# The last other block of x loaded by SyncE behind the sixth weights, splits placed anew, own centring reordered

## The chip, the cores and the metric

The kernel runs on one Trainium2 chip, as the same program on 8 cores with different data and no exchange between them. The metric is the device time in microseconds of the slowest core, the median of the runs. The profile comes from one execution, seen on its slowest core (core 7), with span and clock of all eight beside it.

## The reference, cut to what matters

```python
def reference(x, Wq, Wk, Wv, Wo, w_gate, w_up, w_down):   # x: 2 x 2048 x 512
    xn = _layernorm(x)                                    # over the last axis, no weights
    qf, kf = xn @ Wq.T, xn @ Wk.T                         # rank 64
    scores = einsum('hr,bir,bjr->bhij', ones, qf, kf)     # the same for all 16 heads
    attn = softmax(scores)
    s = (attn @ (xn @ Wv.T)) @ Wo.T
    g = silu((silu(xn @ w_gate.T) * (xn @ w_up.T)) @ w_down.T)
    return x + s * g                                      # hidden size of the FFN: 2048
```

The lines are shortened from the original; shapes stand in comments.

## The kernel before, in words

Each core computes 512 tokens ("own") of one batch and sees all 2048 of that batch. The tokens stand in 16 tiles of 128; tiles 0 to 3 are its own, and the other twelve form three other blocks of 512. All matrix products keep single precision by splitting each operand into a high part (ScalarE copies it, `_hi`) and a rest (VectorE subtracts, `_lo`), and by multiplying high with high, low with high and high with low (`SPLIT`), three matmuls of 512 columns for each 128x128 block.

The stages on TensorE, in its program order:

- Wv and Wo are folded into one 512x512 matrix (`fold_first`, `fold_split`), which is copied out and stored to DRAM.
- The own tiles are normalised by hand: VectorE takes statistics (line 787) and aggregates them (line 955), GpSimd subtracts the mean from tiles 0 to 2 (line 336, `CENTRED_BY_POOL = 3`), VectorE from tile 3 (line 805), and TensorE transposes the four tiles (line 427). VectorE's small instructions that depend on each other wait on semaphores, as `aggregate` does for the statistics of its own tile.
- The feed-forward network runs as a loop over 16 chunks c of 128 hidden units: gate(c) (12 matmuls, line 384), up(c) (12, line 519) and down(c-1) (12, line 384). gate(c) waits for the split gate weights of its chunk and for `gate_scaled` of chunk c-1; up(c) waits for `mul_done` of chunk c-1.
- Beside the chunks other work is slipped in: the key products of the other blocks (`make_keys`, 8 matmuls, line 447), the scores (line 466), and at the end exponentials and splits for attention. The table `BESIDE`, filled by `put(stage, indices, places)`, says at which part (GATE, UP, DOWN, REST) of which chunk each engine runs the piece of a stage that belongs to it. So one line of the table moves work on ScalarE, VectorE and TensorE alike, and each engine executes what stands there in that order.
- Attention (`attend`, line 566, 192 matmuls) and the output product follow. The first of them waits for `mul_done` of all chunks.

Loads. SyncE issues nearly all DMAs in one written order, each with its wait ahead of it on SyncE. For chunk c these are the gate and up weights (`load_gu(c)`, line 271, 512 KB, double buffered, it waits for up(c-2)) and then the down weights (`load_down(c)`, line 275, 256 KB, it waits for down(c-2)). As the wait of `load_down(c-1)` stands ahead of `load_gu(c)`, the weights of chunk 4 are issued only after down(1). Behind the weights of chunks 1 to 3 comes 1 MB of the other tokens each (`load_x` of SyncE, line 281, rows of 2 KB). The transposed other blocks (`xr_whole`, 1 MB each, 8 KB for a partition) come from SyncE for blocks 1 and 2 (lines 296 and 298); for block 3 ScalarE issues the DMA (line 633) at part (3, GATE), after `keys_done` 1. `split_x` 8 to 11 split that block, and `make_keys(3)` needs all four.

Of the kernel before, what the change touches and what calls it, by code (L numbers as in the profile page):

```python
# [35 lines left out]
KD = DIM // P  # L36
TT = N // P
BLOCKS = SEQ // N
# [5 lines left out]
NEWTON_STEPS = 3  # L44
QUAD, QUADS = 32, 4
WARM_UP = 8
CENTRED_BY_POOL = 3
HIGH_FIRST = (9, 11, 12, 13, 14,)
LOW_FIRST = (9, 11, 13, 14,)
GATE, UP, DOWN, REST = range(4)  # L50
# [6 lines left out]
def put(stage, indices, *places):  # L57

    each = -(-len(indices) // len(places))
    for n, i in enumerate(indices):  # L60
        BESIDE[places[n // each]].append((stage, i))
# [1 line left out]

put("stats", range(TT, TILES), (0, DOWN), (1, REST), (2, UP), (3, UP), (4, GATE), (5, UP))
put("own_split", [0], (1, REST))
put("load_x", [3], (3, GATE))
put("store_fold", range(2, KD), (0, GATE))
put("sum_wk", [0], (1, GATE))
put("split_x", range(KD), (0, REST), (1, GATE))
# [4 lines left out]
put("split_x", range(KD, 2 * KD), (2, REST), (3, GATE))  # L74
put("keys", [2], (3, DOWN))
put("keys_split", [2], (4, UP))
put("split_x", range(2 * KD, 3 * KD), (4, DOWN), (4, REST))
put("keys", [3], (5, UP))
put("keys_split", [3], (5, UP))
put("guess", [1], (5, DOWN))  # L80
put("scores", range(TILES), (6, UP), (6, DOWN), (7, GATE), (7, UP), (7, DOWN), (8, GATE), (8, UP), (8, DOWN))
put("find_max", [0], (8, REST))
put("shift", range(TILES), (9, UP), (9, REST), (10, UP), (10, DOWN), (11, UP), (12, UP), (13, UP), (14, UP))
EXP_AT = 12
EXP_BESIDE = 4
put("exp", range(EXP_BESIDE), (EXP_AT, REST))
put("split_p", range(EXP_BESIDE), (EXP_AT + 1, REST), (EXP_AT + 2, REST))
XN_BESIDE = 8
put("split_xn", range(XN_BESIDE), (7, GATE), (8, GATE), (9, REST), (10, GATE), (10, DOWN), (11, GATE), (12, REST), (14, DOWN))


def build_program():
# [6 lines left out]
    xt = given("xt", [BLOCKS - 1, P, KD, N])  # L99
# [7 lines left out]
    with ExitStack() as ctx:  # L107
# [23 lines left out]
        xr_whole, xr_lo, xr_hi = zip(*[split_in_place(f"xr{u}", [P, KD, N], before) for u in range(2)])  # L131
# [94 lines left out]
        keys_done, keys_hi, keys_lo = sem("keys_done"), sem("keys_hi"), sem("keys_lo")  # L226
        own_done, own_hi, own_lo = sem("own_done"), sem("own_hi"), sem("own_lo")
        xr_loaded = [sem(f"xr_loaded{u}") for u in range(2)]
# [37 lines left out]
        @block.sync  # L266
        def _(sp):
            def load_gu(c):

                wait(sp, up_done, c - 1)  # L270
                sp.dma_start(gu_whole[c % 2][:], wgu[c]).then_inc(gu_loaded[c % 2], 16)

            def load_down(c):
                wait(sp, down_done, c - 1)
                sp.dma_start(down_whole[c % 2][:], wdown[c]).then_inc(down_loaded[c % 2], 16)

            def load_wvo(j):
                sp.dma_start(fold_whole[:, j], wvo[j]).then_inc(wvo_loaded[j], 16)  # L278

            def load_x(n):  # L280
                sp.dma_start(xn_whole[:, tiles_of(n), :], x[tiles_of(n)].rearrange("t p d -> p t d")
                             ).then_inc(x_loaded[TT + n - 1], 16)

            for i, half in enumerate(HALVES):
                sp.dma_start(fold_whole[:, 0, WO, half], wvo[0, :, WO, half]).then_inc(wo_first_loaded[i], 16)  # L285
            for j in range(1, KD):
                load_wvo(j)
            for t in range(TT):
                sp.dma_start(xn_whole[:, t, :], x[t]).then_inc(x_loaded[t], 16)
            for part in (GATE, UP):  # L290
                sp.dma_start(gu_whole[0][:, part], wgu[0, :, part]).then_inc(gu_first_loaded[part], 16)
            sp.dma_start(wqk_whole[:], wqk).then_inc(wqk_loaded, 16)
            load_down(0)
            load_gu(1)
            load_x(1)
            sp.dma_start(xr_whole[1][:], xt[0]).then_inc(xr_loaded[1], 16)
            load_down(1)
            sp.dma_start(xr_whole[0][:], xt[1]).then_inc(xr_loaded[0], 16)

            for c in range(2, HC):  # L300
                load_gu(c)
                if c < BLOCKS:
                    load_x(c)
                if c == 2:
                    sp.wait_ge(fold_copied, KD)
                    sp.dma_start(fold_dram, fold_out[:]).then_inc(fold_stored, 16)
                load_down(c)

            sp.wait_ge(down_done, HC)
            sp.dma_start(vo_whole[:], fold_dram).then_inc(vo_loaded, 16)  # L310
            sp.dma_start(x_res[:], x[tiles_of(0)].rearrange("t p d -> p t d")).then_inc(res_loaded, 16)
            for i, (t, cols) in enumerate(OUT_PARTS):
                sp.wait_ge(out_ready, i + 1)
                sp.dma_start(out[t][:, cols], x_res[:, t, cols]).then_inc(out_stored, 16)
            sp.wait_ge(out_stored, 16 * len(OUT_PARTS))

        @block.gpsimd
        def _(pool):
# [50 lines left out]

            for t in range(CENTRED_BY_POOL):  # L370
                centre(t)
# [239 lines left out]
        def _(act):  # L611
# [15 lines left out]
                act.wait_ge(xt_done, k + 1)  # L627
                copy(xt_own[:, HI, k, :], ps[:, TURN_BANKS[k], :]).then_inc(xt_hi, 1)

            def load_x(n):  # L630

                act.wait_ge(keys_done, n - 2)
                act.dma_start(xr_whole[n % 2][:], xt[n - 1]).then_inc(xr_loaded[n % 2], 16)

            def split_x(i):
                n, k = divmod(i, KD)
                n += 1
# [53 lines left out]
            def store_fold(k):  # L691
                act.wait_ge(fold_done, k + 1)
                copy(fold_out[:, k, :], ps[:, k, :]).then_inc(fold_copied, 1)

            stages = {"load_x": load_x, "split_x": split_x, "centre_wk": centre_wk, "store_fold": store_fold,
                      "keys": make_keys, "keys_split": split_keys, "own_split": split_own, "scores": scores,
                      "exp": exponentials, "split_p": split_p, "split_xn": split_xn}

# [62 lines left out]
        def _(dve):  # L761
            links = [0]

            def rest(dst, whole, first):

                return nc.vector.tensor_tensor(dst, whole, first.bitcast(F32), ALU.subtract)  # L766
# [15 lines left out]
            def statistics(t):  # L782
                if t < TT:
                    dve.wait_ge(x_loaded[t], 16)
                elif t % TT == 0:
                    dve.wait_ge(x_loaded[TT + t // TT - 1], 16)
                nc.vector.bn_stats(stats[:, t, :], xn_whole[:, t, :]).then_inc(stats_ready, 1)
# [150 lines left out]
            def split_xn(j):  # L938
# [4 lines left out]
                else:  # L943
# [4 lines left out]
            stages = {"stats": statistics, "sum_wk": sum_wk, "centre_wk": centre_wk, "guess": lambda _: guess(), "own_split": split_own, "split_x": split_x,  # L948
                      "keys": make_keys, "keys_split": split_keys, "own": make_own, "scores": scores, "find_max": find_max, "shift": shift,
                      "split_p": split_p, "split_xn": split_xn}  # L950
# [12 lines left out]
            for j in range(1, KD):  # L963
                if j < KD - 1:
                    dve.wait_ge(wvo_loaded[j], 16)
                    nc.vector.tensor_copy(fold_hi[:, j, WV], fold_whole[:, j, WV]).then_inc(wv_hi_ready, 1)
                    dve.wait_ge(wv_hi_ready, j + 2)
                else:
                    dve.wait_ge(last_wv_hi, 1)
                rest(fold_lo[:, j, WV], fold_whole[:, j, WV], fold_hi[:, j, WV]).then_inc(wv_lo, 1)  # L970
                dve.wait_ge(wo_hi_ready, j + 2)
                rest(fold_lo[:, j, WO], fold_whole[:, j, WO], fold_hi[:, j, WO]).then_inc(wo_lo, 1)
            for t in range(TT):
                statistics(t)
                aggregate(t)
                if t >= CENTRED_BY_POOL:
                    centre(t)
# [88 lines left out]
```

## Time and profile before

| what | value |
|---|---|
| median of 3 runs | 232.29 us (232.13 to 247.64) |
| profiled execution, own time | 231.57 us |
| its span, slowest core (7) | 230.0 us |
| spans of the eight cores | 226.4 to 230.0 us |
| TensorE busy, core 7 | 221.3 us |
| VectorE, ScalarE, GpSimd busy | 166.2, 117.7, 11.4 us |
| HBM read and written | 24.38 MB, 2.10 MB |

The span runs from the first to the last instruction of a core; the execution's own time is 1.57 us longer than the span of core 7. Busy times are those of one core. A chunk's block of 12 matmuls takes 2.72 us where nothing interrupts it.

### The profile page before, as it was taken

The page shows a single profiled execution, that of the slowest core. Times are in us where ns is not written, and L with a number is a line of the kernel's source. Part 1 is how long each engine was busy: PE and PEld are TensorE (multiplying, and loading weights), DVE is VectorE, ACT ScalarE, POOL GpSimd, SP SyncE. Part 2 cuts the span into 40 slices and gives each one's busy share as a digit, 9 for nine tenths or more (in the row PEclk, how much of TensorE's full clock was granted, in tenths as well). Part 3 has the DMA queues.
Part 4 walks back from the last instruction along what each step waited for, and adds up shares of the span by engine and source line. Part 5 has one row for each costly group of instructions (what it writes and reads, how often), then busy time and mean ns, then how long its engine had stood idle before and what let it go on. Part 6 is the DMA issues. An engine that isn't in the chain of part 4 may idle for free.

```text
span 230.0 us, 3488 instructions; the slowest of 8 cores (226.4 to 230.0 us)
## 1 busy us (share of the span) xinstructions
PE 221.3 (96%) x990; PEld 182.7 (79%) x990; DVE 166.2 (72%) x300; ACT 117.7 (51%) x201; POOL 11.4 (5%) x35
## 2 busy tenths in 40 slices
PE   6899999999699999999999999999999999999994
PEld 6786888887588888888888788888878888888884
DVE  1588897695778679686998994479940799983255
ACT  3138936471464536666444553775535999802200
POOL 1027000000000034000000000000000000000000
PEclk9999999999899999999999999999999999999999
DMA  4999996927304032221303403421102800000013
GB/s 138 236 315 329 332 276 261 284 76 269 137 1 140 0 137 58 81 69 72 135 5 136 137 16 123 141 83 55 46 0 64 303 1 0 0 3 0 0 46 137
DMA packets 10050, 26.69 MB, mean 116 GB/s; under 512 B 944, under 2 KB 1712, under 8 KB 9392
## 3 DMA queue, kind: packets, MB, share of 16 engines
q1 hardware_dynamic: 9600, 25.17, 34.0%
q10 hardware_dynamic: 432, 1.31, 1.7%
q8 instruction: 8, 0.13, 0.2%
q14 instruction: 10, 0.08, 0.2%
HBM read 24.38 MB, written 2.10 MB: 115 GB/s over the span
## 4 chain that ended last, share of the span: by engine, by line
PE 85%; DMA 9%; DVE 2%; POOL 1%; issue 1%; SPq 1%; ACT 1%; DVEq 0%; ACTq 0%; POOLq 0%
PE ps L384 41%; PE ps L566 19%; PE ps L519 18%; DMA fold_whole<-wvo 4%; DMA gu_whole<-wgu 4%; PE ps L466 3%; PE ps L447 2%; PE ps L482 1%; POOL xn_whole L336 1%; DVE fold_lo L766 1%; PE ps L427 0%; SPq L278 0%; SPq L285 0%; DVE gu_lo L766 0%; PE ps L415 0%
## 5 line engine op out<-in xcount | busy, mean ns | idle before, releaser
L384 PE MATMUL ps<-xt_own,gu_hi 128*128 128x512 f32 x120 | 38.1, 399 | 2.1 <-DVE gu_lo L766 2.0
L519 PE MATMUL ps<-xt_own,gu_hi 128*128 128x512 f32 x128 | 39.7, 392 | 0.0
L766 DVE TENSOR_TENSOR gu_lo<-gu_whole,gu_hi 128x512 fp32r<-128x512 f32 x32 | 21.9, 684 | 18.5 <-ACT gu_hi L613 18.5
L384 PEld LDWEIGHTS ps<-xt_own,gu_hi 128*128 128x128 f32 x120 | 22.8, 192 | 7.6 <-issue 2.9
L731 ACT ACTIVATE silu<-silu 128x512 f32<-128x512 f32 x16 | 10.1, 632 | 35.7 <-DVE silu L822 35.7
L519 PEld LDWEIGHTS ps<-xt_own,gu_hi 128*128 128x128 f32 x128 | 24.2, 190 | 5.1
L613 ACT ACTIVATE gu_hi<-gu_whole 128x512 fp32r<-128x512 f32 x32 | 19.5, 622 | 13.5 <-DMA gu_whole<-wgu 13.5
L566 PE MATMUL ps<-p_hi,xn_hi 128*128 128x512 f32 x64 | 25.0, 390 | 0.3 <-issue 0.3
L519 PE MATMUL ps<-xt_own,gu_lo 128*128 128x512 f32 x64 | 24.9, 389 | 0.0
L384 PE MATMUL ps<-down_hi,gated_hi 128*128 128x512 f32 x64 | 24.9, 389 | 0.0
L566 PE MATMUL ps<-p_lo,xn_hi 128*128 128x512 f32 x64 | 24.9, 389 | 0.0
L566 PE MATMUL ps<-p_hi,xn_lo 128*128 128x512 f32 x64 | 24.9, 389 | 0.0
L384 PE MATMUL ps<-down_hi,gated_lo 128*128 128x512 f32 x64 | 24.9, 389 | 0.0
L384 PE MATMUL ps<-down_lo,gated_hi 128*128 128x512 f32 x64 | 24.9, 389 | 0.0
L384 PE MATMUL ps<-xt_own,gu_lo 128*128 128x512 f32 x60 | 24.0, 401 | 0.0
L933 DVE TENSOR_TENSOR p_sum<-p_sum,p_whole 128x512 f32<-128x512 f32 x15 | 10.3, 684 | 9.2 <-ACT p_whole L672 9.2
L566 PEld LDWEIGHTS ps<-p_hi,xn_hi 128*128 128x128 f32 x64 | 12.0, 188 | 3.2 <-issue 0.7
L519 PEld LDWEIGHTS ps<-xt_own,gu_lo 128*128 128x128 f32 x64 | 12.1, 189 | 2.6
L384 PEld LDWEIGHTS ps<-down_hi,gated_hi 128*128 128x128 f32 x64 | 12.0, 188 | 2.6
L384 PEld LDWEIGHTS ps<-down_hi,gated_lo 128*128 128x128 f32 x64 | 12.0, 188 | 2.5
L566 PEld LDWEIGHTS ps<-p_lo,xn_hi 128*128 128x128 f32 x64 | 12.0, 188 | 2.5
L384 PEld LDWEIGHTS ps<-down_lo,gated_hi 128*128 128x128 f32 x64 | 12.0, 188 | 2.5
(135 smaller groups left out, 391.3 us busy)
## 6 DMA issues: line engine op xcount, KB each, us to landing
gu_whole<-wgu SPq DMA_DIRECT2D x15, 512.0 KB, 4.3
down_whole<-wdown SPq DMA_DIRECT2D x16, 256.0 KB, 2.6
xn_whole<-x SPq DMA_DIRECT2D x3, 1024.0 KB, 9.9
xr_whole<-xt SPq DMA_DIRECT2D x2, 1024.0 KB, 18.2
fold_whole<-wvo SPq DMA_DIRECT2D x3, 512.0 KB, 9.2
xn_whole<-x SPq DMA_DIRECT2D x4, 256.0 KB, 10.3
fold_scratch<-fold_out SPq DMA_DIRECT2D x1, 1024.0 KB, 11.8
xr_whole<-xt ACTq DMA_DIRECT2D x1, 1024.0 KB, 8.4
```

What stands on the lines that cost most here:

```text
L336: nc.gpsimd.tensor_tensor(xn_whole[:, t, :], xn_whole[:, t, :], mv[:, t, 0:1].broadcast_to([P, DIM]), ALU.subtract).then_inc(centred_pool, 1)
L384: ins = mm(dst, stat(a), mov(b), start=(first and i == 0), stop=(last and i == 2))
L447: last = mm(ps[:, B_SIDE, :], wkk[:, k, :], (xr_hi, xr_lo)[b][n % 2][:, k, :], start=(k == 0 and b == HI), stop=(k == KD - 1 and b == LO))
L466: last = mm(ps[:, B_SIDE + j % 2, :], keys[:, j * P:(j + 1) * P], qs[:, h, :], start=(h == HI), stop=(h == LO))
L482: return mm(ps[:, GATE_BANK[0], :], (gu_hi, gu_lo)[a][0][:, 0, k, :], xt_own[:, b, k, :], start=first, stop=last)
L519: last = mm(ps[:, UP_BANK[c], :], (gu_hi, gu_lo)[a][c % 2][:, 1, k, :], xt_own[:, b, k, :], start=(k == 0 and i == 0), stop=(k == KD - 1 a ...
L566: last = mm(ps[:, B_AX + k, :], xn[a][:, j, k * P:(k + 1) * P], p[b][:, j, :], start=(j == 0 and i == 0), stop=(j == TILES - 1 and i == 2))
L613: return nc.scalar.activation(dst, src, ACT.Copy)
L731: nc.scalar.activation(silu[:, c % 2, :], silu[:, c % 2, :], ACT.Silu).then_inc(silu_done, 1)
L766: return nc.vector.tensor_tensor(dst, whole, first.bitcast(F32), ALU.subtract)
L933: nc.vector.tensor_tensor(p_sum[:], p_sum[:], p_whole[:, j, :], ALU.add).then_inc(summed, 1)
```

## The change

Four edits, all of them in order and place; the arithmetic is the same.

1. The load of the third other block of x leaves ScalarE's program and stands in SyncE's, directly behind the gate and up weights of chunk 5 (`XR_BEHIND = 5`, the sixth).
2. `CENTRED_BY_POOL` goes from 3 to 2: VectorE now centres tiles 2 and 3.
3. VectorE's own statistics run one tile ahead of the aggregations.
4. Table entries: `split_x` 10 and 11 from (4, REST) to (4, DOWN); `keys_split` 3 from (5, UP) to (5, DOWN); `split_xn` 3 from (10, GATE) to (10, REST), 4 from (10, DOWN) to (11, GATE), 5 from (11, GATE) to (11, REST), 7 from (14, DOWN) to (13, GATE). Index 6 stays.

```diff
-CENTRED_BY_POOL = 3
+CENTRED_BY_POOL = 2
...
-put("load_x", [3], (3, GATE))
...
-put("split_x", range(2 * KD, 3 * KD), (4, DOWN), (4, REST))
+put("split_x", range(2 * KD, 3 * KD), (4, DOWN), (4, DOWN))
...
-put("keys_split", [3], (5, UP))
+put("keys_split", [3], (5, DOWN))
...
+XR_BEHIND = 5
...
-put("split_xn", range(XN_BESIDE), (7, GATE), (8, GATE), (9, REST), (10, GATE), (10, DOWN), (11, GATE), (12, REST), (14, DOWN))
+put("split_xn", range(XN_BESIDE), (7, GATE), (8, GATE), (9, REST), (10, REST), (11, GATE), (11, REST), (12, REST), (13, GATE))
...
                 if c < BLOCKS:
                     load_x(c)
+                if c == XR_BEHIND:
+                    sp.wait_ge(keys_done, 1)
+                    sp.dma_start(xr_whole[1][:], xt[BLOCKS - 2]).then_inc(xr_loaded[1], 16)
...
-            def load_x(n):
-
-                act.wait_ge(keys_done, n - 2)
-                act.dma_start(xr_whole[n % 2][:], xt[n - 1]).then_inc(xr_loaded[n % 2], 16)
...
+            statistics(0)
             for t in range(TT):
-                statistics(t)
+                if t + 1 < TT:
+                    statistics(t + 1)
                 aggregate(t)
                 if t >= CENTRED_BY_POOL:
                     centre(t)
```

SyncE's program from the weights of chunk 3 to those of chunk 6, before (`gu` are gate and up weights, `down` down weights, the digit is the buffer):

```order
L271 DMA gu1_whole<-wgu 128x1024
L281 DMA xn_whole<-x 128x4x512
L275 DMA down1_whole<-wdown 128x512
L271 DMA gu0_whole<-wgu 128x1024
L275 DMA down0_whole<-wdown 128x512
L271 DMA gu1_whole<-wgu 128x1024
L275 DMA down1_whole<-wdown 128x512
L271 DMA gu0_whole<-wgu 128x1024
```

And now:

```order
L271 DMA gu1_whole<-wgu 128x1024
L281 DMA xn_whole<-x 128x4x512
L275 DMA down1_whole<-wdown 128x512
L271 DMA gu0_whole<-wgu 128x1024
L275 DMA down0_whole<-wdown 128x512
L271 DMA gu1_whole<-wgu 128x1024
L306 DMA xr1_whole<-xt 128x2048
L275 DMA down1_whole<-wdown 128x512
L271 DMA gu0_whole<-wgu 128x1024
```

The 1 MB load stands between the gate and up weights of chunk 5 and the down weights of chunk 5; in the program before it is not on this engine at all.

VectorE's program at the own tiles, before (`stats`, then `mv` is the aggregation; the tensor-scalar instruction is the centring):

```order
L787 BN_STATS stats<-xn_whole 128x6
L955 BN_AGGR mv<-stats 128x2
L787 BN_STATS stats<-xn_whole 128x6
L955 BN_AGGR mv<-stats 128x2
L787 BN_STATS stats<-xn_whole 128x6
L955 BN_AGGR mv<-stats 128x2
L787 BN_STATS stats<-xn_whole 128x6
L955 BN_AGGR mv<-stats 128x2
L805 TENSOR_SCALAR xn_whole<-xn_whole,mv 128x512
L810 RECIPROCAL rstd<-std 128x4
```

And now:

```order
L785 BN_STATS stats<-xn_whole 128x6 x2
L953 BN_AGGR mv<-stats 128x2
L785 BN_STATS stats<-xn_whole 128x6
L953 BN_AGGR mv<-stats 128x2
L785 BN_STATS stats<-xn_whole 128x6
L953 BN_AGGR mv<-stats 128x2
L803 TENSOR_SCALAR xn_whole<-xn_whole,mv 128x512
L953 BN_AGGR mv<-stats 128x2
L803 TENSOR_SCALAR xn_whole<-xn_whole,mv 128x512
L808 RECIPROCAL rstd<-std 128x4
```

One centring more stands on VectorE, ahead of the last aggregation, and every aggregation has another instruction between itself and its own statistics.

VectorE's program at the end of chunk 12 and in chunk 13, before (`gated` is the product of gate and up, `silu` the scaled gate, `p_whole` the scores that are shifted):

```order
L766 TENSOR_TENSOR gated0_lo<-gated0_whole,gated0_hi 128x512
L944 SCALAR_TENSOR_TENSOR xn_lo<-xn_whole,mv,xn_hi 128x512
L766 TENSOR_TENSOR gu0_lo<-gu0_whole,gu0_hi 128x512
L822 TENSOR_TENSOR silu<-ps,rstd_row 128x512
L923 TENSOR_TENSOR p_whole<-p_whole,max_row 128x512 x2
L1001 TENSOR_TENSOR gated1_whole<-ps,silu 128x512
```

And now:

```order
L764 TENSOR_TENSOR gated0_lo<-gated0_whole,gated0_hi 128x512
L942 SCALAR_TENSOR_TENSOR xn_lo<-xn_whole,mv,xn_hi 128x512
L764 TENSOR_TENSOR gu0_lo<-gu0_whole,gu0_hi 128x512
L942 SCALAR_TENSOR_TENSOR xn_lo<-xn_whole,mv,xn_hi 128x512
L820 TENSOR_TENSOR silu<-ps,rstd_row 128x512
L921 TENSOR_TENSOR p_whole<-p_whole,max_row 128x512 x2
L1001 TENSOR_TENSOR gated1_whole<-ps,silu 128x512
```

A second `xn_lo` stands ahead of the scaled gate of chunk 13; before, it came in chunk 14.

## Rows read from the trace of the kernel before

**Rows 1.** Page, busy time: TensorE's busy us, share of the span, instructions.

```profile
PE 221.3 (96%) x990; PEld 182.7 (79%) x990; DVE 166.2 (72%) x300; ACT 117.7 (51%) x201; POOL 11.4 (5%) x35
```

**Rows 2.** Cores: span and mean granted TensorE clock.

```profile
core 4: 228.3 us, clock 1.000
...
core 6: 226.4 us, clock 0.999
core 7: 230.0 us, clock 0.993
```

**Rows 3.** Chain that ended last, core 7, in order of time: start us, us, what.

```profile
48.20 9.73 DMA gu_whole<-wgu
...
59.69 4.37 PE ps L384 x12
64.06 2.95 PE ps L519 x12
67.01 5.44 PE ps L384 x24
...
127.75 0.12 issue
127.87 3.00 PE ps L384 x12
...
155.38 2.72 PE ps L519 x12
...
168.97 0.34 issue
```

**Rows 4.** Timeline of TensorE, core 7, at gate(4): start, us, [idle before <-releaser].

```profile
59.69 0.70 PE L384 MATMUL ps<-xt_own,gu_hi 128*128 128x512 f32 x2 [2.01 <-DVE gu_lo L766]
```

**Rows 5.** Windows, core 7: busy times, then granted clock, DMA share, GB/s.

```profile
60.00:65.00 5.00, 5.00 (x16) 3.98 (x15) 5.00 (x10) 0.80 (x2) 0.00 (x0) 0.66 0.35 137
```

**Rows 6.** Waits of TensorE, core 4: us in total, times, longest.

```profile
PE ps L384 <- DVE gu_lo L766: 2.3, 1, 2.3
```

**Rows 7.** DMA issues of chunks 3, 4, 5 and xr, core 7: start, us to landing.

```profile
L271 SPq DMA_DIRECT2D gu_whole<-wgu x1: 382/382/382, 38.2 to 38.2; - x1
...
DMA to landing us min/median/max: 7.1/7.1/7.1
...
L271 SPq DMA_DIRECT2D gu_whole<-wgu x1: 1349/1349/1349, 48.2 to 48.2; - x1
...
DMA to landing us min/median/max: 9.7/9.7/9.7
...
L271 SPq DMA_DIRECT2D gu_whole<-wgu x1: 382/382/382, 58.2 to 58.2; - x1
...
DMA to landing us min/median/max: 4.3/4.3/4.3
...
L633 ACTq DMA_DIRECT2D xr_whole<-xt x1: 339/339/339, 49.1 to 49.1; - x1
...
DMA to landing us min/median/max: 8.4/8.4/8.4
```

**Rows 8.** Timeline of VectorE, GpSimd and TensorE, core 7, at the own tiles.

```profile
17.59 0.69 DVE L787 BATCH_NORM_STATS2 stats<-xn_whole 128x6 f32<-128x512 f32 x1
18.39 0.18 DVE L955 BATCH_NORM_AGGREGATE mv<-stats 128x2 f32<-128x6 f32 x1
18.69 0.66 DVE L805 TENSOR_SCALAR xn_whole<-xn_whole,mv 128x512 f32<-128x512 f32 x1
...
16.03 3.04 POOL L336 TENSOR_TENSOR xn_whole<-xn_whole,mv 128x512 f32<-128x512 f32 x3 [14.10 <-DVE mv L955]
...
19.21 1.07 PE L427 MATMUL ps<-ident,xn_whole 128*128 128x128 f32 x8 [0.37 <-POOL xn_whole L336]
```

**Rows 9.** Timeline of VectorE, core 7, at the product and the xn split of chunks 13, 14.

```profile
153.90 0.69 DVE L1001 TENSOR_TENSOR gated_whole<-ps,silu 128x512 f32<-128x512 f32 x1 [0.97 <-ACT silu L731]
...
162.78 0.74 DVE L944 SCALAR_TENSOR_TENSOR xn_lo<-xn_whole,mv,xn_hi 128x512 fp32r<-128x512 f32 x1
```

More of the change, by code:

```diff
@@ L693, in store_fold @@
                 copy(fold_out[:, k, :], ps[:, k, :]).then_inc(fold_copied, 1)
-            stages = {"load_x": load_x, "split_x": split_x, "centre_wk": centre_wk, "store_fold": store_fold,
+            stages = {"split_x": split_x, "centre_wk": centre_wk, "store_fold": store_fold,
                       "keys": make_keys, "keys_split": split_keys, "own_split": split_own, "scores": scores,
```

## The prediction

> **What bounds the kernel now.** I read the busy times first: TensorE is busy 221.3 of 230.0 us on the slowest core, so a change can only win where TensorE stands still or runs below its full clock [rows 1]. The spans of the cores come next: 226.4 us on core 6 and 230.0 on core 7, with the same program and nearly the same clock elsewhere [rows 2]. Something of 3 to 4 us happens on core 7 and not on core 6. The chain that ended last says where. From 48.20 it runs for 9.73 us through the DMA that brings gate and up weights; then come the splits, and TensorE starts gate(4) at 59.69 [rows 3]. TensorE's timeline has the wait: 2.01 us until `gu_lo` [rows 4]. Without it gate(4) would start at 57.68. Behind the wait the granted clock falls from its 2.4 GHz level: it averages 0.66 between 60 and 65 us, so part of that stretch is at 1.2 GHz [rows 5]. The 12 matmuls of gate(4) take 4.37 us and the 12 of up(4) 2.95, where 24 undisturbed ones take 5.44 [rows 3]. That is 7.32 - 5.44 = 1.88 us more. Core 4 waits 2.3 us at the same place [rows 6] and keeps a clock of 1.000 with a span of 228.3 [rows 2], so the fall of the clock doesn't follow from the length of the wait alone.
>
> Why are these weights late? The DMA issues tell: the weights of chunk 4, issued at 48.2, take 9.7 us; the 1 MB of `xr` issued by ScalarE at 49.1 takes 8.4 and lands at the same moment, 57.5 to 57.9. The weights of chunk 5, with no 1 MB load beside them, take 4.3 us; those of chunk 3, with 1 MB of x issued behind them by the same engine, take 7.1 [rows 7].
>
> **The change part by part, on core 7, against the profiled execution's 231.57 us.**
>
> *Load moved, chunk 4.* With `xr` gone from there, the weights of chunk 4 should take some 4.3 us, at most the 7.1 of chunk 3. Landing at 57.9 and first matmul at 59.69 are 1.8 us apart, so they must land by 55.9, that is 7.7 us after 48.2. Both values are inside. The wait and the slow stretch go: -2.01 - 1.88 = -3.89 us.
>
> *Load moved, chunk 5.* The weights of chunk 5 now have the 1 MB behind them on SyncE. They are issued at 58.2. Their deadline is tighter than that of chunk 4, as chunks 2 and 3 each hold a key product and chunk 4 holds none. gate(4), up(4) and down(3) take 3 x 2.72 = 8.16 us from 57.68, so gate(5) is due at 65.84, and the weights must land by 65.84 - 1.8 = 64.0: they have 5.8 us. The lower end is the 4.3 of rows 7 (no wait), the nearest row is chunk 3's 7.1 (1.3 us wait), the upper end is 9.7 (3.9 us wait). On the other cores there are shorter ones than core 7's 7.1, and the new load comes in 8 KB pieces where x came in 2 KB ones; I take 6.5 us. That is a wait of 0.7, and 0.3 for the restart: a block of 12 after a small pause took 3.00 instead of 2.72 [rows 3]. +1.0 us.
>
> The Trainium skill ("DMA: Bandwidth & Descriptors", section "Queues, rings and completion order") says that SyncE and ScalarE each own one ring on each of the same 16 DMA engines, that an engine takes turns between rings, and that within one ring descriptors are consumed in order. By that the 8.4 and 9.7 us of rows 7 are two rings sharing, and in one ring the weights would keep their lead. The 7.1 us of chunk 3 agrees only in part: it is between sharing and being alone.
>
> *`xr` itself, the new wait.* It is issued at about 58.6 and takes 8.4 us, as before, so it lands near 67.0. ScalarE now waits for it in (4, DOWN), with `gated_hi` of chunk 4 and then the scaling of chunk 5 queued behind; VectorE likewise. Four splits on two engines take about 3.2 us to the last one (0.6 to 0.7 us each, as the VectorE instructions of that size in [rows 8, 9], with ScalarE one ahead of VectorE), so key product 3 can start at 70.2. TensorE gets there after gate(5) and three quarters of up(5): 65.84 + 2.72 + 2.04 = 70.6, later still if gate(5) waited. `gated_lo` of chunk 4 is needed only at down(4), after 73. Cost 0; if `xr` takes 9.7 us, 0.9 us without a wait at gate(5). On SyncE the down weights of chunk 5 and all later ones stand behind an issue of 0.4 us whose own wait (key product 1) is long over: 0.
>
> *Own tiles.* TensorE waits 0.37 us for GpSimd's third centring and then transposes tiles 2 and 3 from 19.21 on, 8 transposes in 1.07 us [rows 8]. Now VectorE does tile 2. Statistics end at 18.28, aggregation starts at 18.39: each of the four aggregations waits about 0.1 to 0.2 us for its own statistics, and three or four of these gaps go, while one centring of about 0.6 us comes. VectorE is as late with tile 3 as before, 19.35. Tile 2 is ready near 18.5, and tile 3's transposes start at 19.5 instead of 19.65. -0.15 us, with ends of -0.4 (the whole wait) and +0.3 (VectorE's gaps stay).
>
> *Table, chunk 10.* The 0.12 us of issue and the long first block, 3.00, at 127.75 are gate(11) waiting for its split weights, which stand on VectorE behind the scaled gate of chunk 10 and two `xn_lo` ahead of that. One of the two goes. -0.12 - 0.28 = -0.4; ends 0 and -0.4.
>
> *Table, chunks 13 to 15.* A 0.74 us `xn_lo` now stands ahead of the scaled gate of chunk 13, and ScalarE's function and VectorE's product follow in a chain: the product ends at 153.90 + 0.69 = 154.59 now [rows 9], then at about 155.3. up(14) starts at 155.38 and needs it [rows 3]; with a wake-up of 0.25 us it waits 0.2 and restarts for 0.28: +0.5. The same `xn_lo` is gone from chunk 14, so VectorE's last product comes no later than before, and the 0.34 us before attention [rows 3] shrinks by what TensorE lost. Net +0.1, ends -0.6 and +0.5. The moved `keys_split` and `split_x` are covered by VectorE's idle time: 0.
>
> *Sum:* -3.89 + 1.0 - 0.15 - 0.4 + 0.1 = -3.34, from 231.57 to 228.2 us. Core 6, which has no wait at gate(4), stands at 226.4 + 1.57 = 228.0 already and loses at most tenths, so another core takes over at nearly the same value. The runs that count stand at 232.13 and 232.29, 0.6 to 0.7 above the profiled one; I carry 0.4 of that: **228.6 us**. A difference within 2% (4.6 us) is about what a measurement of this kernel can't tell from no change.
>
> **The rivals.**
> *The new load is hidden altogether:* chunk 5's weights land within 5.8 us on all cores, as 4.3 allows. Then the +1.0 goes: 227.2, carried to 227.6. Against it stands the 7.1 of chunk 3.
> *The wait moves and the clock falls there too:* core 7 lost 1.88 us after 2.01 us of waiting, core 4 nothing after 2.3. With 1.2 us of wait at gate(5) and that 1.88: 227.2 + 3.1 = 230.3, carried to 230.7.
> *The new load shares instead of following, slower than before:* chunk 5's weights take the 9.7 us that chunk 4's took beside `xr`, against 5.8: a wait of 3.9 and the 1.88 of slow clock, 227.2 + 5.8 = 233.0 against 231.57, carried to 233.4. The place is gate(5); it decides from a latency of about 8.3 us on. For it: chunk 5 has 2 us less room than chunk 4. Against it: 7.1 us behind one engine.
> The Trainium skill ("DMA: Bandwidth & Descriptors", section "Issuing engines are not separate DMA queues") speaks for this one: transfers of different issuers run on the same 16 DMA engines and interleave, and another issuer saves only issue time.
> *It does nothing:* chunk 4's weights are late for another reason, as other cores' traffic, and stay over 7.7 us: 231.5 to 232. Against it: the 4.3 us of chunk 5 ten us later.
>
> **How the numbers follow.** Forecast 0.48, hidden 0.24, clock falls 0.13, shared and slower 0.08, nothing 0.07. Low end: hidden, with the good ends of the small terms, 227.0. High end: the falling clock and a little over, 231.3; above it lie the last two cases and a bit. Faster by over 2% means below 227.6: half of the hidden case and some luck of the forecast, 0.18. Slower by over 2% would need over 236.9, which no case reaches: 0.02. The rest is 0.80.
>
> **What would show it.** Right: gate(4) starts near 57.5 without a wait; clock 1.00 between 60 and 65; chunk 5's weights land 5 to 7 us after issue, gate(5) waits 0 to 1.3; key product 3 waits less than 0.5; tile 2's transposes wait for VectorE, not GpSimd; no gap before gate(11), a small one before up(14). Wrong: a wait at gate(4) as before, a wait of over 2 us at gate(5), a clock below 1 around 66 to 71, or a wait of over 1 us at key product 3.

## The result, and the profile after

The kernel with the change takes 228.25, 229.08 and 229.16 us in the undisturbed executions, the kernel before 232.13, 232.29 and 232.50 us. The ratio is 0.985, with a 95% interval from 0.981 to 0.989. (Two more executions of the new kernel, of 259.9 and 247.1 us, with four cores at a granted clock of 0.82 and two at 0.88, and one of the kernel before, of 247.6 us, are left out of the comparison.) The forecast was 228.6 us; the middle value is 229.1.

The cores come first, as in [rows 2]. This is the view of all cores of the new kernel: span and mean granted TensorE clock.

```profile
core 0: 225.1 us, clock 1.000
...
core 3: 226.6 us, clock 1.000
...
core 6: 225.4 us, clock 0.998
core 7: 227.6 us, clock 1.000
```

All eight lie between 225.1 and 227.6 us, where they lay between 226.4 and 230.0, and no core has a clock of 0.993 any more. The profiled execution takes 229.08 us by its own time, 2.5 less than before, and the span of core 7 is 2.5 us shorter. This is the page's line of busy times:

```profile
PE 220.1 (97%) x990; PEld 181.4 (80%) x990; DVE 166.9 (73%) x301; ACT 117.7 (52%) x201; POOL 10.5 (5%) x34
```

The work is that of [rows 1], with one centring gone from GpSimd to VectorE. Where was the time won? This is the chain that ended last on core 7 (start us, us, what), around the moved load:

```profile
57.62 0.38 SPq L271
58.09 9.16 DMA xr_whole<-xt
67.34 0.64 ACT xr_hi L616
...
69.88 0.70 DVE xr_lo L764
70.58 0.14 issue
70.72 2.08 PE ps L450 x8
```

The weights of chunk 4 no longer stand in the chain. Now the load of `xr` does, from SyncE. The DMA issues of core 7 say the same: the weights of chunks 4 and 5, then `xr`, each with its start and its time to landing.

```profile
L271 SPq DMA_DIRECT2D gu_whole<-wgu x1: 426/426/426, 47.6 to 47.6; - x1
...
DMA to landing us min/median/max: 4.1/4.1/4.1
...
L271 SPq DMA_DIRECT2D gu_whole<-wgu x1: 383/383/383, 57.6 to 57.6; - x1
...
DMA to landing us min/median/max: 5.9/5.9/5.9
...
L306 SPq DMA_DIRECT2D xr_whole<-xt x1: 381/381/381, 58.1 to 58.1; - x1
...
DMA to landing us min/median/max: 9.2/9.2/9.2
```

Chunk 4's weights take 4.1 us instead of 9.7 [rows 7] (4.1 to 5.6 on the eight cores), chunk 5's 5.9 (3.6 to 6.3), and `xr` 9.2 (7.7 to 9.3). The windows of core 7 (busy times by engine, granted clock, DMA share, GB/s) show the stretch of [rows 5] at its full clock level:

```profile
60.00:65.00 5.00, 5.00 (x24) 4.04 (x22) 2.54 (x5) 2.02 (x4) 0.00 (x0) 1.00 0.97 224
```

TensorE's timeline has the waits that there are now on core 7 between the own tiles and attention (start, us, instruction, idle time before it and its releaser):

```profile
65.29 0.70 PE L387 MATMUL ps<-xt_own,gu_hi 128*128 128x512 f32 x2
...
70.72 0.47 PE L450 MATMUL ps<-xr_hi,wkk 128*128 128x512 f32 x1 [0.38 <-DVE xr_lo L764]
...
132.80 0.70 PE L387 MATMUL ps<-xt_own,gu_hi 128*128 128x512 f32 x2 [0.37 <-DVE silu L820]
...
150.06 0.70 PE L387 MATMUL ps<-xt_own,gu_hi 128*128 128x512 f32 x2 [0.67 <-DVE silu L820]
```

The single wait of 2.01 us has gone [rows 4]: gate(4) starts with no gap before it.

```profile
56.96 0.62 PE L387 MATMUL ps<-xt_own,gu_hi 128*128 128x512 f32 x2
```

gate(5) starts at 65.29 with hardly a gap, and there are three small waits: at key product 3, at gate(12) and at gate(14). The last two, for the scaled gate of the chunk before, were not on core 7 at all, and together with the longer blocks behind them they cost more than anything else that the change added. The chain shows how gate(14) is reached:

```profile
133.31 5.67 DMA gu_whole<-wgu
...
139.60 0.63 ACT silu L729
...
141.61 0.69 DVE gated_whole L1001
...
143.09 1.28 ACT L670
...
146.58 0.62 ACT xn_hi L682
147.30 0.48 DVE xn_lo L942
147.78 0.19 issue
147.97 0.42 DVE gu_lo L764
...
149.23 0.69 DVE silu L820
149.92 0.14 issue
150.06 2.98 PE ps L387 x12
153.04 3.05 PE ps L522 x12
```

It begins with a late load of weights (chunk 13), runs through ScalarE's table load and exponentials, and ends on VectorE, where two `xn_lo` stand ahead of `silu`; the second of them is the one that the table moved. The two blocks behind the wait take 2.98 and 3.05 us instead of 2.72.

### The profile page after: what moved, and what is told of

It is laid out like the page before. It is cut to its first block, busy times and chain, and to the rows that moved or that the text cites. A ratio compares the mean times of both kernels' runs of the same rounds, so it can differ in the third digit from the quotient of the medians.

```text
span 227.6 us, 3488 instructions; the slowest of 8 cores (225.1 to 227.6 us)
## 1 busy us (share of the span) xinstructions
PE 220.1 (97%) x990; PEld 181.4 (80%) x990; DVE 166.9 (73%) x301; ACT 117.7 (52%) x201; POOL 10.5 (5%) x34
## 4 chain that ended last, share of the span: by engine, by line
PE 80%; DMA 10%; issue 3%; DVE 3%; ACT 2%; SPq 1%; DVEq 0%; ACTq 0%
PE ps L387 35%; PE ps L569 19%; PE ps L522 15%; DMA xr_whole<-xt 4%; PE ps L418 4%; PE ps L469 3%; DMA fold_whole<-wvo 3%; PE ps L450 3%; DMA gu_whole<-wgu 2%; PE ps L485 1%; DVE xr_lo L764 1%; PE ps L430 1%; ACT L670 1%; ACT p_whole L670 1%; SPq L285 0%
## 5 line engine op out<-in xcount | busy, mean ns | idle before, releaser
L522 PE MATMUL ps<-xt_own,gu_hi 128*128 128x512 f32 x128 | 39.6, 390 | 0.0
L387 PE MATMUL ps<-xt_own,gu_hi 128*128 128x512 f32 x120 | 37.3, 392 | 1.1 <-DVE silu L820 1.0
L522 PEld LDWEIGHTS ps<-xt_own,gu_hi 128*128 128x128 f32 x128 | 23.9, 188 | 5.3 <-issue 0.4
L387 PEld LDWEIGHTS ps<-xt_own,gu_hi 128*128 128x128 f32 x120 | 22.2, 188 | 6.7 <-issue 2.2
L522 PE MATMUL ps<-xt_own,gu_lo 128*128 128x512 f32 x64 | 25.0, 390 | 0.0
L387 PE MATMUL ps<-xt_own,gu_lo 128*128 128x512 f32 x60 | 23.4, 390 | 0.0
L569 PEld LDWEIGHTS ps<-p_hi,xn_lo 128*128 128x128 f32 x64 | 12.0, 188 | 2.5
## 6 DMA issues: line engine op xcount, KB each, us to landing
xn_whole<-x SPq DMA_DIRECT2D x3, 1024.0 KB, 10.8
```

Source lines behind the costliest of these rows:

```text
L387: ins = mm(dst, stat(a), mov(b), start=(first and i == 0), stop=(last and i == 2))
L522: last = mm(ps[:, UP_BANK[c], :], (gu_hi, gu_lo)[a][c % 2][:, 1, k, :], xt_own[:, b, k, :], start=(k == 0 and i == 0), stop=(k == KD - 1 a ...
L569: last = mm(ps[:, B_AX + k, :], xn[a][:, j, k * P:(k + 1) * P], p[b][:, j, :], start=(j == 0 and i == 0), stop=(j == TILES - 1 and i == 2))
```

## The experiments

The runs were timed on three more chips, each with the kernel before beside it: a1 to a4 on the first, b1, b2, b4 and c1 on the second, b3, c2, d1 and d2 on the third. None of these gave TensorE the full clock throughout: the mean granted clock was about 0.95 on all cores on the first, 0.98 on cores 0 to 3 and 0.90 on 4 to 7 on the second, 0.97 and 0.925 on the third. So no single part of the change was timed at a clock of 1.00. For the second and third chips no ratio is formed; the waits and latencies, read core by core, carry the argument there.

### One ring or two: where xr is issued

a3 is the new kernel with the load given back to ScalarE, at nearly the moment at which SyncE issues it:

```diff
-                if c == XR_BEHIND:
-                    sp.wait_ge(keys_done, 1)
-                    sp.dma_start(xr_whole[1][:], xt[BLOCKS - 2]).then_inc(xr_loaded[1], 16)
+put("load_x", [3], (4, GATE))
```

> The whole change, but xr is issued by ScalarE at the start of chunk 4, within a microsecond of when SyncE issues it in the change. Only the issuing engine differs. Theory of two sharing rings: chunk 5's weights take 8 to 10 us instead of 3.6 to 6.3, gate(5) waits 2 to 4 us, the clock may fall, the kernel is slower than before by 0.5 to 2 us (ratio 1.002 to 1.010). Rival (only the time of the issue matters, not the ring): 4 to 6.5 us, ratio as the whole change, 0.985.

Measured: 238.09 us against 236.34 for the kernel before, ratio 1.009 (1.005 to 1.013). gate(5) waits 0.37, 2.59, 1.26, 2.79, 2.54, 0.88 and 1.45 us on cores 0, 1, 2, 3, 4, 5 and 7. This is core 3: the two issues with their times to landing, and then TensorE's timeline.

```profile
L633 ACTq DMA_DIRECT2D xr_whole<-xt x1: 334/334/334, 60.3 to 60.3; - x1
...
DMA to landing us min/median/max: 7.3/7.3/7.3
...
L271 SPq DMA_DIRECT2D gu_whole<-wgu x1: 382/382/382, 61.2 to 61.2; - x1
...
DMA to landing us min/median/max: 8.7/8.7/8.7
```

```profile
71.61 0.70 PE L384 MATMUL ps<-xt_own,gu_hi 128*128 128x512 f32 x2 [2.79 <-DVE gu_lo L766]
```

From ScalarE, `xr` makes the weights of chunk 5 land after 6.1 to 8.9 us (8 to 10 were expected); behind them on SyncE it leaves them at 3.6 to 6.3, and at 3.5 to 6.4 in a1 below, on the same chip as a3. In a3 the load is issued 0.8 us ahead of the weights. That this is not the point is shown by the kernel before, where it was issued 0.4 to 0.9 us behind them and they took 7.9 to 10.0 (9.7 on core 7 [rows 7]), and by a4. a4 is the kernel before with only the load moved, behind the weights of chunk 4, the very ones that it delayed:

```diff
-put("load_x", [3], (3, GATE))
+XR_BEHIND = 4
```

> The kernel before with xr issued by SyncE behind the weights of chunk 4, at nearly the moment at which ScalarE issued it. Only the issuing engine differs from before. Theory of two rings: chunk 4's weights take 4 to 7 us, under the 7.7 us that they have, so no wait at gate(4), none at gate(5), ratio 0.982 to 0.988. Rival (the time of the issue is what counts): 8 to 10 us and the wait as before, ratio 1.00.

Measured: 235.81, ratio 0.9966 (0.9937 to 0.9994). The weights of chunk 4 take 3.5 to 5.7 us, and no core waits over 0.1 us at gate(4), gate(5) or key product 3. The gain of 1.2% or more that was expected did not come with it. Counted from the issue of the weights, the load stands where it stood in the kernel before, within half a microsecond; only its issuer differs, and 7.9 to 10.0 us become 3.5 to 5.7. The same holds on the third chip: 3.4 to 6.9 us in d2, with the load in this place, against 6.3 to 9.1 in b3, which leaves it to ScalarE. The DMA issues of core 1 of a4, the slowest of them:

```profile
L271 SPq DMA_DIRECT2D gu_whole<-wgu x1: 382/382/382, 51.8 to 51.8; - x1
...
DMA to landing us min/median/max: 5.7/5.7/5.7
...
L306 SPq DMA_DIRECT2D xr_whole<-xt x1: 381/381/381, 52.2 to 52.2; - x1
...
DMA to landing us min/median/max: 7.7/7.7/7.7
```

The load behind one SyncE issue neither takes the 512 KB ahead of it back to 8 us nor is late itself. So the rival "shares instead of following" falls for one issuer, and something like it holds for two. The Trainium skill ("DMA: Bandwidth & Descriptors", section "Queues, rings and completion order") says that within one ring descriptors are consumed in order and that an engine takes turns between rings. The latencies of a3, a4 and the kernel before agree with both halves.

a2 is the other half of the change, the new kernel with the load where it was, on ScalarE at (3, GATE); against a3 it differs in one line:

```diff
-put("load_x", [3], (4, GATE))
+put("load_x", [3], (3, GATE))
```

> The whole change, but xr is again issued by ScalarE in chunk 3 as before. Theory: the wait of about 2 us at gate(4) is back on some cores, chunk 4's weights take 8 to 10 us, ratio 0.995 to 1.003. Rival (own tiles and table matter): ratio 0.985 to 0.992.

Measured: 235.39, ratio 0.9945 (0.9918 to 0.9972). The weights of chunk 4 take 6.4 to 9.0 us again, but gate(4) waits only 0.52 us on core 1 and 0.16 on core 2. On this chip the wait that the change is made against hardly exists, with the load where it always was. The ratio lies just below the 0.995 to 1.003 of the theory and above the rival's 0.992, and it is the lowest of the four runs here: everything in the change but the load's place gained half a per cent, which no run on this chip takes apart.

### The load alone, and what the table adds

a1 is the kernel before with the load behind the weights of chunk 5 and nothing else; d1 adds two table entries to it:

```diff
-put("split_x", range(2 * KD, 3 * KD), (4, DOWN), (4, REST))
+put("split_x", range(2 * KD, 3 * KD), (4, DOWN), (4, DOWN))
...
-put("keys_split", [3], (5, UP))
+put("keys_split", [3], (5, DOWN))
```

> The kernel before with edit 1 alone: the 1 MB of xr issued by SyncE behind the weights of chunk 5. Theory (the load beside chunk 4's weights was the cost): gate(4) waits less than 0.3 us on every core, chunk 4's weights land within 6 us, the slowest core loses 2.5 to 3.5 us, ratio 0.983 to 0.989. Rival (the other edits bring the gain): under 1 us, ratio above 0.995. If the late xn split of the change costs what its trace shows before gate(14), this kernel is even 0.3 to 0.7 us faster than the whole change.

> The kernel before with the load moved behind the weights of chunk 5, the splits 10 and 11 of xr in (4, DOWN) and keys_split 3 in (5, DOWN); own tiles and xn splits as before. Theory: splits 10 and 11 in (4, REST) stood behind gated_hi and the scaling of chunk 5, and that is why the load alone (a1) made key product 3 wait up to 1.76 us. With these entries the wait is at most 0.6 us on every core, and the time is 0.5 to 1.5 us below that of a1 relative to before, so a ratio of 0.985 to 0.992 at a clock of 1.00, 0.994 to 1.001 near 0.95. Rival (the wait is xr landing late, whatever the table says): key product 3 waits over 1 us on some core, ratio within 0.003 of a1's 1.0066 where the clock is near 0.95.

Measured: a1 238.04, ratio 1.0066 (1.0020 to 1.0111), slower than before, where a gain of 2.5 to 3.5 us was expected. The latencies came as expected, with 3.4 to 5.4 us for chunk 4's weights and no wait at gate(4), but on this chip there was little to win there (a2), and gate(5) waits 0.46 us on core 1. Key product 3 waits 1.76 us on core 6, 1.58 on core 3 and up to 0.56 on three more. d1: 240.06 against 239.94 on the third chip, and key product 3 waits on core 0 for 0.66 us, just over the expected limit of 0.6, and on core 1 for 0.09. VectorE's timeline shows what the table does, first core 6 of a1, then core 0 of d1:

```profile
73.22 1.29 DVE L764 TENSOR_TENSOR xr_lo<-xr_whole,xr_hi 128x512 fp32r<-128x512 f32 x2 [1.91 <-ACT xr_hi L616]
74.43 0.69 DVE L764 TENSOR_TENSOR gated_lo<-gated_whole,gated_hi 128x512 fp32r<-128x512 f32 x1
75.03 1.29 DVE L764 TENSOR_TENSOR xr_lo<-xr_whole,xr_hi 128x512 fp32r<-128x512 f32 x2
```

```profile
70.94 2.50 DVE L764 TENSOR_TENSOR xr_lo<-xr_whole,xr_hi 128x512 fp32r<-128x512 f32 x4 [0.66 <-ACT xr_hi L616]
```

In a1 `gated_lo` stands between the pairs. From landing to key product 3 it takes 4.1 us on each of the five cores of a1 that wait, 3.5 on core 0 of d1, and 3.5 on the waiting cores of the changed kernel. So the table entry is worth 0.6 to 0.7 us. The rest of a1's 1.76 is the load itself, which took 10.8 us on core 6 and 10.4 on core 3, against 9.1 on core 0 of d1. Both theories have a share; mine, that the table explains it all, was too strong.

### The xn splits: gate(12) and gate(14)

Four variants. b1 is the change with split 7 back in (14, DOWN). b2 is the change with `XR_BEHIND = 4`. b4 has both, and `LOW_FIRST` without chunk 11. d2 is b2 with the whole row of `split_xn` as before. The last line here is d2's; in b1 and b4 only its last place goes back.

```diff
-XR_BEHIND = 5
+XR_BEHIND = 4
...
-LOW_FIRST = (9, 11, 13, 14,)
+LOW_FIRST = (9, 13, 14,)
...
-put("split_xn", range(XN_BESIDE), (7, GATE), (8, GATE), (9, REST), (10, REST), (11, GATE), (11, REST), (12, REST), (13, GATE))
+put("split_xn", range(XN_BESIDE), (7, GATE), (8, GATE), (9, REST), (10, GATE), (10, DOWN), (11, GATE), (12, REST), (14, DOWN))
```

> The whole change with the xn split 7 back at (14, DOWN). Theory: the wait for the scaled gate of chunk 13 ahead of gate(14), 0.67 us on core 7 of the change, shrinks by 0.66 us (under 0.2 us on every core at a clock of 1.00), and a wait of 0.3 to 0.7 us ahead of attention returns, so 0.3 to 0.7 us are won at most, ratio against the change 0.997 to 1.000. Rival (the late weights of chunk 13 alone cause it): the wait at gate(14) stays over 0.4 us.

> The whole change with XR_BEHIND = 4: the load of xr behind chunk 4's weights on SyncE. Theory (one ring keeps the weights ahead, and chunk 4 has 2 us more room than chunk 5): no wait at gate(4), none at gate(5), none at key product 3, where the change waits 0.15 to 0.4 us on three cores; 0.3 to 0.8 us faster than the change. Rival (the load beside chunk 4's weights costs as before whatever the ring): a wait of 1 to 2 us at gate(4), slower than the change by 2 us.

> The change with XR_BEHIND = 4, the xn split 7 back at (14, DOWN), and chunk 11 out of LOW_FIRST, so that VectorE scales gate 11 before it splits the gate weights of chunk 12. Theory: the waits of 0.3 to 0.8 us for the scaled gate ahead of gate(12) go too, as that scaling no longer stands behind a DMA; 0.7 to 1.7 us faster than the change. Rival: the wait comes back on the weights of chunk 12 themselves at the same place, and this kernel equals the one with XR_BEHIND = 4.

> The change with xr behind the weights of chunk 4 (XR_BEHIND = 4) and the whole row of xn splits as before. Theory: no wait at gate(4), gate(5) or key product 3, as in a4 and b2; the waits at gate(12) of 0.3 to 0.8 and at gate(14) of up to 0.9 for the scaled gate go or fall under 0.35, since split 4 stands ahead and split 7 behind again; the 0.12 us and the long block at gate(11) come back (0.1 to 0.4 us). Time within 0.5 us of c2 and rather below it. Rival (the xn splits cost nothing wherever they stand, the weights of chunk 12 that come in 5 us set gate(12)): gate(12) still waits over 0.4 on at least two cores.

Measured on the second chip: the kernel before 243.51, b1 243.54, b2 243.18, b4 243.27, all set by cores at a clock of 0.90; the differences are below what can be told there. On the third chip: before 239.94, d2 239.02, with runs from 238.4 to 241.7 among the two.

*gate(14).* With split 7 in (13, GATE) it waits in the change (0.67, 0.43 and 0.16 on three cores; 0.71, 0.38 and 0.10 in the repeat c2) and in b2 (0.90 and 0.14 on two). With split 7 in (14, DOWN), in b1, b4 and d2, none of 24 cores waits there. That looks clear, but two runs weaken it. c1, the change itself on the chip of b1, has no wait at gate(14) either, so b1, which undoes this one edit, decides nothing. And d1, with the split in (14, DOWN), waits there on cores 0 and 7:

```profile
154.10 0.47 PE L387 MATMUL ps<-xt_own,gu_hi 128*128 128x512 f32 x1 [0.23 <-DVE silu L820]
...
158.28 0.47 PE L387 MATMUL ps<-xt_own,gu_hi 128*128 128x512 f32 x1 [0.21 <-DVE silu L820]
```

With the split moved the waits are longer, up to 0.90 against 0.23, and on more cores, but they also come without it. The trace of core 7 gives the sum: `silu` had 0.8 us of slack before (151.04 + 0.68 + 0.14 = 151.86, gate(14) at 152.66), the split costs 0.66, and the wait is 0.67. The remaining 0.8 us fit the weights of chunk 13, which took 5.67 us instead of 4.6.

*gate(12).* Here I had blamed the xn splits too, and d2 says no. Its core 3, with the old row, has the longest of these waits, 0.99 us. VectorE's timeline of d2, core 3:

```profile
135.07 0.69 DVE L764 TENSOR_TENSOR gu_lo<-gu_whole,gu_hi 128x512 fp32r<-128x512 f32 x1 [2.38 <-ACT gu_hi L616]
135.68 0.75 DVE L942 SCALAR_TENSOR_TENSOR xn_lo<-xn_whole,mv,xn_hi 128x512 fp32r<-128x512 f32 x1
136.35 0.68 DVE L820 TENSOR_TENSOR silu<-ps,rstd_row 128x512 f32<-128x512 f32 x1
```

`silu` of chunk 11 stands behind `gu_lo` of chunk 12 and one `xn_lo`, before the change as after it (`LOW_FIRST` lists the chunks in which VectorE splits the next gate weights before it scales the gate, and 11 is among them). b3, with the whole table of the kernel before, waits there as long on its core 0, 0.99 us behind a load of 6.3. So gate(12) waits for its own weights by way of VectorE. From landing to gate(12) there are 2.9 us on core 7 of the new kernel. The room for the load is then 136.32 - 128.2 - 2.9 = 5.2 us before and 132.44 - 124.8 - 2.9 = 4.7 now: the 0.40 us won at gate(11) came out of it. The loads of chunk 12 agree. Before, one core had over 5.2 us (core 1, 5.4) and waited 0.21. Now six have 5.0 to 5.4 and wait 0.32 to 0.77, and the two with 4.2 and 4.4 don't. d2's core 3 has 5.9 us. b4 tests the same from the other side: with chunk 11 out of `LOW_FIRST`, gate(12) waits for `gu_lo` itself, 0.24, 0.81, 0.76 and 0.54 us on cores 1, 3, 4 and 7. The order on VectorE only chooses the name of the wait.

### The own tiles alone

b3 is the kernel before with `CENTRED_BY_POOL = 2` and statistics one tile ahead.

```diff
-CENTRED_BY_POOL = 3
+CENTRED_BY_POOL = 2
...
+            statistics(0)
             for t in range(TT):
-                statistics(t)
+                if t + 1 < TT:
+                    statistics(t + 1)
                 aggregate(t)
```

> The kernel before with the own tiles of the change alone: VectorE centres tiles 2 and 3, statistics one tile ahead. Theory: TensorE's transposes of tiles 2 and 3 start 0.1 to 0.5 us earlier and in one stretch (16 transposes from about 17.7), and as everything behind them waits for the weights of chunk 4, the gain is lost at gate(4), whose weights are issued earlier only as far as down(1) ends earlier: ratio 0.998 to 1.001. Rival (own tiles set the time): 0.3 us or more off the span of every core, ratio under 0.998. The weights of chunk 4 take 8 to 10 us again, and gate(4) waits as before.

Measured: 239.61 against 239.94, no difference that can be told. The weights of chunk 4 take 6.3 to 9.1 us and gate(4) waits 0.97, 0.94, 0.24, 1.14 and 1.12 us on five cores. The runs scatter from 238.5 to 240.4, so half a microsecond would not be seen. The expectation that gate(4) takes the gain away isn't shown, and the full-clock traces speak against it: with TensorE 0.56 us ahead, the changed kernel also issues the weights of chunk 4 earlier, at 47.6 on core 7 instead of 48.2.

### The change once more, on slower clocks

c1 and c2 are the changed kernel, unaltered.

> The whole change once more, unaltered, beside its variants. The first comparison gave a ratio of 0.985 where the granted clock was 1.00 on all cores; the edits alone ran where it was about 0.95. Theory: the gain depends on the clock, since at 0.95 a block of TensorE is longer and chunk 4's weights have more time; at a clock near 0.95 the ratio is 0.990 to 1.000, at 1.00 again 0.982 to 0.988. Rival: the ratio is 0.985 at either clock and the single edits don't add up.

> The change once more, on whatever clock this chip grants. If the gain of the first comparison is the wait at gate(4) and the slow clock behind it, it depends on the clock: where all cores hold a granted clock of 1.00, a ratio of 0.983 to 0.990 to the kernel before; where they are near 0.95, TensorE takes longer for chunks 2 and 3, the weights of chunk 4 have more room, and 0.994 to 1.001 comes out. Rival (the gain is a property of the order of work alone): 0.985 at any clock. In the profile no wait at gate(4), at gate(5) at most 0.5 us, at gate(12) 0.3 to 0.8 for the scaled gate on some cores.

Measured: 243.54 against 243.51 (c1), and 239.36 against 239.94 (c2, runs of both between 238.7 and 241.7). The gain of 1.5% doesn't appear on these chips. Both expectations had this for such clocks; that the clock is the reason is not shown by it. On cores 0 to 3 of the second chip, at 0.98, the spans average 229.0 with the change and 229.6 before; on those of the third, at 0.97, 230.5 in both. The windows show what differs. First core 7 of b3, then core 7 of c2, from 40 to 60 and from 60 to 80 us:

```profile
40.00:60.00 20.00, 20.00 (x83) 16.58 (x82) 12.59 (x20) 7.90 (x15) 0.00 (x0) 0.89 0.65 184
60.00:80.00 20.00, 18.53 (x78) 14.78 (x77) 16.01 (x26) 10.03 (x19) 0.00 (x0) 0.96 0.33 80
```

```profile
40.00:60.00 20.00, 20.00 (x83) 16.58 (x83) 15.35 (x26) 9.74 (x18) 0.00 (x0) 0.90 0.50 132
60.00:80.00 20.00, 20.00 (x82) 16.52 (x81) 14.23 (x23) 9.77 (x18) 0.00 (x0) 0.87 0.51 132
```

Both run at 0.89 to 0.90 ahead of gate(4). b3 then stands idle for 1.47 us and is granted 0.96, c2 is never idle and is granted 0.87. From the issue of chunk 4's weights to that of chunk 7's, b3 takes 31.1 us (51.1 to 82.2) and c2 30.2 (51.5 to 81.7). So 1.46 us of waiting cost 0.9, and 0.6 came back as clock. That, with the shorter wait at gate(4) on these chips (1.1 us at most in b3, 2.3 in the kernel before at full clock [rows 6]), would leave little to gain. It is one pair of cores: argued, not shown.

## Why the prediction was right, and where it was not

The path on core 7, step by step, in the order of the sum:

| step | predicted, us | core 7 |
|---|---|---|
| chunk 4's weights: wait and slow stretch | -3.89 | -3.89 |
| gate(5), load behind its weights | +1.0 | +0.3 |
| key product 3 | 0 (up to 0.9) | +0.7 |
| own tiles, by gate(4) | -0.15 | -0.6 |
| gate(11) | -0.4 | -0.4 |
| gate(12) | none | +0.6 |
| chunks 13 to 15 and before attention | +0.1 | +0.8 |
| sum | -3.34 | -2.5 |

*Chunk 4.* gate(4) starts without a wait on every core, at 56.96 on core 7, and gate(4) and up(4) take 5.44 us there instead of 7.32. That `xr` from another issuer beside the weights made them late is shown by a3 and a4, each with the load at about the same moment on the other engine. That this is worth 3.89 us is read from the two traces at full clock alone; almost half of it, 1.88, is the stretch at a lower clock, which the kernel before had on cores 0, 3 and 7 and not on core 4. The rival that the move does nothing is out for the latency and, on that chip, for the wait. So is the rival of a falling clock there: with no wait of over half a microsecond left in this stretch, no core is below 0.998. The rule of the Trainium skill ("DMA: Bandwidth & Descriptors", section "Issuing engines are not separate DMA queues") that transfers of different issuers interleave holds by a3's 6.1 to 8.9 us; it didn't speak against this change, which leaves one issuer.

*gate(5).* The step that took 6.5 us for the weights of chunk 5, by way of chunk 3's 7.1 [rows 7], was too high. They took 5.9, the room was 5.8, and the gap is under 0.2 us. Only cores 3 and 5, with 6.3 and 6.1, wait, 0.44 and 0.15. The chunk-3 row was a poor neighbour: even in the new kernel that load takes 5.1 to 7.1 us, with other megabytes around it in the same stretch. This is the rival "hidden altogether" as far as gate(5) goes.

*Key product 3.* The step took `xr` at 8.4 us and a landing at 67.0; it took 9.2 and landed at 67.3. The stated bound for 9.7 was 0.9, and 0.38 of waiting and 0.27 of a longer block make 0.65. The mechanism stood in the text and was priced at its good end. On the cores with 7.7 us there is no wait.

*Own tiles.* GpSimd no longer holds up core 7, as forecast, but the term was undersized, and it lies beyond its own good end of -0.4. The step had VectorE as late with tile 3 as before, 19.35; it is done at 18.81. The matmuls behind the sixteen transposes start 0.67 us earlier, although TensorE reached the transposes 0.25 us later, and from gate(1) to key product 2 TensorE is 0.56 ahead. Cores 0 and 1 wait 0.33 and 0.37 for GpSimd's tile 1 instead. b3, this edit alone, can't show a gain of that size.

*gate(11), gate(12).* The -0.4 is there, but the prediction stopped at gate(11). The step that failed is the one that counted a closed gap as won without asking what was due behind it: chunk 12's weights are issued at the end of down(9), so 0.4 us less until gate(12) is 0.4 us less room for them. With loads of 5 us, 0.6 was given back, and the sum had no term for it.

*Chunks 13 to 15.* The moved split was followed to the wrong matmul, and the +0.8 lies outside the stated ends of -0.6 and +0.5. The prediction let the function and the product of chunk 13 end late and up(14) wait. But gate(14) waits for the scaled gate itself, two instructions earlier in that chain, and it starts 2.7 us before up(14): it was the first to be late, by 0.67. How much of that is the split and how much the load of chunk 13 is worked out above, not shown. Restarts of 0.6 us follow, and the 0.34 us before attention goes as foreseen, with 0.14 of its block.

The misses have both signs: 1.1 us too pessimistic for gate(5) and the own tiles, 2.0 too optimistic for key product 3, gate(12) and the chunks from 13 on. The total was 0.9 us off on core 7. The 0.4 carried over on top, from the profiled execution to the median, left 0.5, though this time the profiled execution was the median itself. So the chunk 4 term was right by its mechanism, and that the whole came within 0.5 us is in part luck: misses cancelled, and the carry covered almost half of what was left. The forecast holds for a chip that grants the full clock: the prediction took the clock of [rows 2] for given and had no case for one where TensorE is held at 0.90 to 0.95 anyway, where the two repeats show nothing (c1) and 0.2% (c2), less than their runs scatter.

On time, the single edits don't bear out the account on the chip at 0.95: the load's move alone was slower than the kernel before (a1, 1.0066), the rest of the change without it faster (a2, 0.9945). Waits at gate(5) and key product 3 explain part of a1, and the whole change was not timed on that chip. So the cause of the late weights is shown, and the share of each edit in the 1.5% is read from one pair of traces.

Open: whether placing `xr` behind chunk 4's weights with the old row of `split_xn` (d2) beats the change at full clock. In a4, b2 and d2 there is no wait of over 0.1 us at gate(4), gate(5) or key product 3 on any core, and d2 has the lowest median of its chip, but by less than can be told.

## What to carry to other kernels

Where a late load bounds a stage, look first for a large load of another issuer in flight at the same time, and put that one behind the urgent load on the same queue; moving it to a later stage isn't needed for that (a4), and on another issuer it made the weights late at both places where it was seen (the kernel before, a3). A gap that closes shortens the room of everything issued ahead of it and due behind it, so price the next two due times along with the gain. And when a step moves on one engine, list all instructions that wait for something behind it, and check the earliest due, not the end of the chain.

## What was not expected of the hardware

A load of 512 KB with no 1 MB load issued near it doesn't have one latency. For chunks 6 to 15 it took 3.4 to 5.6 us in the kernel before and 3.4 to 5.9 with the change; the mean over all cores went from 3.9 to 4.4 us, and on core 7 from 4.1 to 5.0. Before, core 7 loaded chunk 7 2.8 to 3.4 us later than cores 1, 2, 5 and 6; now all eight do so within 1.6 us of each other, each counted from its own core's first instruction. Whether the traffic of the other cores is the cause wasn't tested.

The granted clock is not a property of the program. The kernel before ran at 1.00 on all cores on one chip, and on three others at 0.95 on average, at 0.98 and 0.90, and at 0.97 and 0.925. Nor does a fall follow a wait by its length: in a3, core 1 waits 2.59 us at gate(5) and has 0.84 from 75 to 80 us, core 3 waits 2.79 and has 1.00 in that window.
